# One program part for attention and experts, with two shared tiles behind the last ranks and x stored transposed

## The diff under test

There is one program part. Buffers of the expert half are laid over buffers of the attention half; the weights lie there too, in `wts_s` for the shared expert and `wts` for the eight others. Positions run to `g = 209`. The shared weights are loaded at position 153 and three experts at 163, 181 and 191, the others behind the loop. The table is made at position 197. The normalised x is stored transposed (`xnT_rows`), as attention's router already had it, in place of rows; shared tiles load it in that form and need no `turn_rows`. Two shared tiles run at positions 197 to 204 and store x + shared + bias over `resid`; 14 run behind the routed ones. The 16 closing jobs (gather, add, normalise, store) come behind the routed tiles, each of the first two early ones ahead of a late tile's. Loops over shared tiles are unrolled. Chunks of weights come every 4.75 positions instead of 5. The diff, cut to its core:

```diff
+N_EARLY = 2
+N_LATE = N_SHARED - N_EARLY
-N_TILES = N_ROUTED + N_SHARED
+N_TILES = N_ROUTED + N_LATE
+STORE_XT = (43, 49)
-CHUNK_AT, CHUNK_STEP = -17, 5
-G_FIRST, G_LAST = -33, NPOS * (NB - 1) + 63
+CHUNK_AT = -17
+EARLY_IN = 153
+TABLE = NPOS * (NB - 1) + 57
+EARLY_AT = tuple(range(197, 205))
+G_FIRST, G_LAST = -33, 209
+def early_order():
+    pieces = [("H", 0, 0), ("H", 0, 1)]
+    for m in range(1, N_EARLY):
+        pieces += [("H", m, 0), ("H", m, 1), ("O", m - 1, 0), ("O", m - 1, 1)]
+    return pieces + [("O", N_EARLY - 1, 0), ("O", N_EARLY - 1, 1)]
+JOBS = [job for k in range(N_LATE) for job in
+        ([(k, None)] if k < N_EARLY else []) + [(N_EARLY + k, N_ROUTED + k)]]
...
 SyncE, in the positions:
-                    sp.wait_ge(S("xn_lo"), 2 * c + u + 1)
-                    sp.dma_start(a["xn_rows"][rows, :].rearrange("(t p) d -> p t d", p=P),
-                                 xnh[:, c % 2, pair(u), :, :].rearrange("p t h d -> p t (h d)")).then_inc(S(f"xn_stored{u}"), 16)
+                def store_turned(c, u):
+                    s = 2 * c + u
+                    sp.wait_ge(S("mc_free"), NTH["xn", c, u] + 1)
+                    sp.dma_start(a["xnT_rows"][s * P:(s + 1) * P, :],
+                                 xnT[:, u].rearrange("p k j q -> p (k j q)")).then_inc(S(f"xnT_stored{u}"), 16)
...
+                    if g == EARLY_IN:
+                        load_shared_weights()
+                    if g in (163, 181, 191):
+                        load_expert((163, 181, 191).index(g))
...
 SyncE, behind them:
+                    sp.wait_ge(S(f"scattered{u}"), 16 * TOPK * NTILE // 2)
...
+                sp.wait_ge(S("tb"), 15)
+                for par in range(2):
+                    row = sp.value_load(tab[0:1, 1, par:par + 1], min_val=0, max_val=N_ROWS - TT)
+                    sp.dma_start(xg[:, par, :, :], a["xg_rows"][bass.ds(row, TT), :].rearrange("(p j) d -> p j d", j=2)
+                                 ).then_inc(S(f"gathered{par}"), 16)
+                sp.dma_start(b2bc[:], a["b2all"][0:NE, :].rearrange("e d -> (e d)").partition_broadcast(P)
+                             ).then_inc(S("b2_in"), 16)
+                for e in range(3, NE):
+                    load_expert(e)
...
+                def load_late(i):
+                    s, par = N_EARLY + i - N_ROUTED, i % 2
+                    sp.wait_ge(S("h_done"), (i - 1) * (HC // 2))
+                    sp.dma_start(xgT[:, par].rearrange("p k t -> p (k t)"), a["xnT_rows"][s * P:(s + 1) * P, :]
+                                 ).then_inc(S(f"late_in{par}"), 16)
...
+                load_rest(0)
+                load_rest(1)
+                load_late(N_ROUTED)
+                load_late(N_ROUTED + 1)
+                for i in range(N_ROUTED, N_TILES):
+                    if i + 2 < N_TILES:
+                        load_late(i + 2)
+                    for n in jobs_of(i):
+                        if n >= 1 and n + 1 < N_SHARED:
+                            load_rest(n + 1)
+                        if n >= 1:
+                            store(n - 1)
+                store(N_SHARED - 1)
...
 GpSimd, behind the routed tiles:
+                def gather_routed(n):
+                    s, par = JOBS[n][0], n % 2
+                    if n >= 2:
+                        wait_apart(pool, S, "routed_added", n - 1)
...
+                for n in range(N_SHARED):
+                    gather_routed(n)
+                    if JOBS[n][1] is not None:
+                        biased(n)
+                    if n >= 1:
+                        root(n - 1)
...
 ScalarE, behind the positions:
+                act.wait_ge(S("tb"), 15)
+                hidden(0, 0)
+                load_rows(1, 0)
...
 VectorE, behind the routed tiles:
+                for i in range(N_ROUTED, N_TILES):
+                    if i + 1 < N_TILES:
+                        split_hidden((i + 1) // 2, (i + 1) % 2)
+                    for n in jobs_of(i):
+                        add_routed(n)
+                        if n >= 1:
+                            finish(n - 1)
+                        combine(n)
...
 TensorE, in the positions and behind them:
+                    if g == TABLE:
+                        counted()
+                    for kind, m, q in early_due(g):
+                        if kind == "H":
+                            early_hidden(m, q)
+                        else:
+                            early_output(m, q)
...
                 def step(h, par, i):
-                    if i is None or i + 2 < N_TILES:
-                        turn_rows(h + 1, par, None if i is None else i + 2)
-                    if i is None or i + 1 < N_TILES:
-                        hidden(h + par, 1 - par)
+                    if i is None or i + 2 <= R_LAST:
+                        turn_rows(h + 1, par)
+                    hidden(h + par, 1 - par, i == R_LAST)
                     output(h, par)
 
-                tiles_of(pe, step)
+                routed_tiles(pe, step)
+                for i in range(N_ROUTED, N_TILES):
+                    if i + 1 < N_TILES:
+                        hidden((i + 1) // 2, (i + 1) % 2, True)
+                    output(i // 2, i % 2, True)
```

More of the change, by code:

```diff
@@ L125, with program @@
 NTH = bank_order()
-def attention_block(nc, a, S, keep):
+def program(nc, a, S, keep):
     with ExitStack() as ctx:
@@ L229, in attention_block, with sb, ps @@
         mc = ps("mc", T)
+    with ExitStack() as ctx:
+        def sb(name, shape, dt):
+            return ctx.enter_context(nc.sbuf_tensor(name, shape, dt))
+        def ps(name, cols):
+            return ctx.enter_context(nc.psum_tensor(name, [P, cols], F32))
+        hf = sb("hf", [P, HC, TT], F32)
+        hh = sb("hh", [P, 2, 2, HC, TT], F16)
+        xgT = sb("xgT", [P, 2, 4, TT], F16)
+        yb = sb("yb", [P, 2, 2, D], F32)
+        ob = yb
+        rs = sb("rs", [P, 2, 2, D], F32)
+        b1 = sb("b1", [P, (NE + 1) * HC], F32)
+        b2s = sb("b2s", [P, D], F32)
+        ge = sb("ge", [P, NE, N_SHARED], F32)
+        io_f = sb("io_f", [P, N_ROUTED + N_SHARED], F32)
+        cum = sb("cum", [P, 3, NE], F32)
+        upto = sb("upto", [P, 2, NE, NE], F32)
+        past = sb("past", [1, 2, N_ROUTED, NE], F32)
+        te = sb("te", [1, 4, N_ROUTED], F32)
+        sb("front_rest", [P, (nc.sbuf_bytes_remaining - front_end) // 2], F16)
+        wts_s = sb("wts_s", [P, EW], F16)
+        wts = sb("wts", [P, NE * EW], F16)
+        xg = sb("xg", [P, 2, 2, 2 * D], F16)
+        b2bc = sb("b2bc", [P, NE * D], F32)
+        yk = [xg[:].rearrange("p a j d -> p (a j d)").bitcast(F32), b2bc[:, 0:4 * D]]
+        yk = [v.rearrange("p (k j d) -> p k j d", k=TOPK, j=2) for v in yk]
+        acc = b2bc[:, 4 * D:8 * D].rearrange("p (a j d) -> p a j d", a=2, j=2)
+        yrow = sb("yrow", [P, 2, 2 * NTILE], F32)
+        st = sb("st", [P, 2, 2, 6], F32)
+        mean_var = sb("mean_var", [P, 2, 2, 2], F32)
+        var_eps = sb("var_eps", [P, 2, 2], F32)
+        rstd = sb("rstd_f", [P, 2, 2], F32)
+        tab = keep["tab"]
+        ident = keep["ident"]
+        hb = [ps(f"hb{i}", 512) for i in range(4)]
+        ybank = [ps(f"yb{i}", 512) for i in range(2)]
+        tr = [ps(f"tr{i}", 512) for i in range(2)]
         def steps(step):
@@ L233, in steps, with routed_tiles @@
                 step(g)
+        def routed_tiles(eng, step):
+            step(0, 0, 0)
+            step(0, 1, 1)
+            with eng.Fori(1, (R_LAST - 4) // 2) as h:
+                step(h, 0, None)
+                step(h, 1, None)
+            for i in range(R_LAST - 4, R_LAST + 1):
+                step(i // 2, i % 2, i)
         with nc.Block() as block:
@@ new lines, in load_rest @@
+                def load_rest(n):
+                    s, par = JOBS[n][0], n % 2
+                    if n < 2:
+                        sp.wait_ge(S("e_out"), N_EARLY)
+                        for u in range(2):
+                            sp.wait_ge(S(f"e_stored{u}"), 16 * (N_EARLY // 2))
+                    else:
+                        sp.wait_ge(S("routed_added"), n - 1)
+                    sp.dma_start(rs[:, par, :, :], a["resid"][s * TT:(s + 1) * TT, :].rearrange("(j p) d -> p j d", p=P)
+                                 ).then_inc(S(f"res_in{par}"), 16)
@@ L307, in _ @@
+                store(N_SHARED - 1)
+                for u in range(2):
+                    sp.wait_ge(S(f"out_stored{u}"), 16 * (N_SHARED // 2))
             @block.gpsimd
@@ L410, in step @@
                         scatter(c, t)
-                steps(step)
-                for u in range(2):
-                    pool.wait_ge(S(f"scattered{u}"), 16 * TOPK * NTILE // 2)
+                    for kind, m, q in early_due(g - 1):
+                        if kind == "H" and q == 1:
+                            if m == 0:
+                                pool.wait_ge(S("b2s_in"), 16)
+                            pool.wait_ge(S(f"e_res_in{m % 2}"), 16 * (m // 2 + 1))
```

(162 more changed lines are left out.)

671 lines of the change are left out of this document (266 added, 405 removed).

## The program it belongs to

```python
x = layernorm(x + attention(x))            # 16 heads of 16, RMS norm of q and k, RoPE, causal
normed = x * rsqrt(mean(x * x) + 1e-08) * norm_weight
shared = relu(normed @ sw1 + sb1) @ sw2 + sb2                       # 256 -> 1024 -> 256
scores, idx = top_k(sigmoid(normed @ router_w.T), 2)                # 2 of 8 experts
w = scores / (sum(scores) + 1e-06)
routed = sum over the 2 experts of w * (relu(normed @ ew1 + eb1) @ ew2 + eb2)
out = layernorm(x + shared + routed)
```

## The kernel as it stood

| what | value |
|---|---|
| time, median of 3 runs | 1103.16 us (1102.85 to 1106.84) |
| time of the profiled execution | 1103.69 us |
| span in its profile | 1102.0 us |
| PE busy | 970.0 us (88%) |
| DVE busy | 638.4 us (58%) |
| ACT busy | 618.8 us (56%) |
| POOL busy | 376.7 us (34%) |
| mean granted TensorE clock | 0.952 |
| chain that ended last | PE 54%; issue 1%; DMA 1%; POOL 1%; ACT 1% |

### Profiler output for the unedited kernel

One profiled execution on the slowest core, in us unless ns is written; L12 is line 12 of the kernel. 1 busy time (PEld: TensorE's weight loads), 2 busy tenths in 40 slices (PEclk: granted clock), 3 DMA queues, 4 the chain that ended last, 5 costly groups with the idle time before them and its releaser, 6 DMA issues.

```text
span 1102.0 us, 28184 instructions
## 1 busy us (share of the span) xinstructions
PE 970.0 (88%) x9372; PEld 741.6 (67%) x9373; DVE 638.4 (58%) x1229; ACT 618.8 (56%) x991; POOL 376.7 (34%) x468
## 2 busy tenths in 40 slices
PE   3788998988889885049999999999999999999995
PEld 1444554545445444038989898989898989898984
DVE  6766898889797665333333333333333333788785
ACT  3588897878777872015454545454545454544441
POOL 4554667585767635500000000000000002554544
PEclk9999998999999996569999999999999999999998
DMA  6433344343534533466761111111111212343433
GB/s 188 164 105 134 132 156 156 114 172 128 181 106 167 192 121 116 162 233 218 244 201 57 38 57 39 56 44 51 48 48 48 67 59 70 115 123 116 125 104 87
DMA packets 67016, 130.59 MB, mean 119 GB/s; under 512 B 7808, under 2 KB 36608, under 8 KB 66816
## 3 DMA queue, kind: packets, MB, share of 16 engines
q1 hardware_dynamic: 49568, 92.38, 25.2%
q10 hardware_dynamic: 11232, 20.45, 5.5%
q0 software_dynamic: 6144, 16.79, 5.2%
HBM read 75.59 MB, written 54.00 MB: 118 GB/s over the span
## 4 chain that ended last, share of the span: by engine, by line
PE 54%; issue 1%; DMA 1%; POOL 1%; ACT 1%; ACTq 0%; DVE 0%; POOLq 0%
PE hb L1327 26%; PE yb L1344 25%; PE tr L1307 2%; DMA xg<-xg_rows 1%; POOL yk L1024 0%; ACT hf L1151 0%; ACT hh L1156 0%; ACTq L1126 0%; POOL rs L1032 0%; DVE yb L1263 0%; POOLq L1014 0%; POOL rstd_f L1039 0%; ACTq L1129 0%; ACTq L1151 0%; DVE yidx L1224 0%
## 5 line engine op out<-in xcount | busy, mean ns | idle before, releaser
L1151 ACT ACTIVATE hf<-hb,b 128x256 f32<-128x256 f32 x440 | 181.6, 468 | 335.9 <-PE hb L1327 335.9
L1327 PE MATMUL hb<-xgT,wts 128*128 128x256 f16 x2640 | 300.7, 274 | 0.2 <-issue 0.2
L1344 PE MATMUL yb<-wts,hh 128*128 x2640 | 297.0, 273 | 0.0
L1327 PEld LDWEIGHTS hb<-xgT,wts 128*128 x2640 | 257.8, 99 | 31.0 <-issue 0.7
L1344 PEld LDWEIGHTS yb<-wts,hh 128*128 128x128 f16 x2640 | 258.3, 98 | 29.9
L1208 DVE TENSOR_TENSOR hh<-hf,hh 128x1024 f16<-128x1024 f32 x110 | 135.0, 1228 | 202.0 <-ACT hh L1156 202.0
L1024 POOL DMA_INDIRECT yk<-y_rows,yidx x64 | 62.0, 969 | 523.6 <-issue 470.7
L447 ACT ACTIVATE prob<-slot 128x1024 f32<-128x1024 f32 x160 | 163.0, 1044 | 30.9 <-PE slot L822 30.9
L1156 ACT ACTIVATE hh<-hf 128x1024 f16<-128x1024 f32 x110 | 116.3, 1057 | 3.5
L844 PE MATMUL ma<-wqkv,xTh 128*128 128x512 f16 (+1 forms) x384 | 84.9, 371 | 15.5 <-DVE xTh L547 10.5
L813 PE MATMUL slot<-stk 64*128 64x128 f16 (+3 forms) x512 | 64.8, 312 | 33.7 <-ACT prob L447 15.5
(11 more groups left out here) (160 smaller groups left out, 1120.1 us busy)
## 6 DMA issues: line engine op xcount, KB each, us to landing
stage<-in_w_all SPq DMA_DIRECT2D x36, 512.0 KB, 4.3
w_split<-chunk_hl SPq DMA_DIRECT2D x36, 512.0 KB, 3.1
wts<-w_split SPq DMA_DIRECT2D x18, 1024.0 KB, 5.2
xg<-xg_rows ACTq DMA_DIRECT2D x39, 256.0 KB, 2.7
y_rows<-yb ACTq DMA_DIRECT2D x39, 256.0 KB, 2.1
xTf<-in_xT SPq DMA_DIRECT2D x8, 512.0 KB, 3.6
xin<-in_x SPq DMA_DIRECT2D x8, 512.0 KB, 5.6
resid<-y SPq DMA_DIRECT2D x16, 256.0 KB, 3.2
```

Source lines behind the costliest of these rows:

```text
L1151: act.activation(hf[:, c, :], hb[c // 2][:, (c % 2) * TT:(c % 2) * TT + TT], ACT.Relu, bias=b1[:, bass.ds(e * HC + c, 1)], scale=1.0 / WS) ...
L1327: last = pe.matmul(hb[hc // 2][:, (hc % 2) * TT:(hc % 2) * TT + TT], weights(e, c, w, hc * P, P), xgT[:, par, x * DC + c, :], start=(n == ...
L1344: last = pe.matmul(ybank[par][:, j * D:(j + 1) * D], hh[:, par, x, hc, P * j:P * j + P], weights(e, DC + hc * D // CH, w, hc * D % CH, D), ...
```

## Expected

TensorE, idle from 453 to 475 us, was taken to bound the kernel afterwards, busy for 515 of 515 us. Sum: 1103 - 21 - 7 - 8 - 3 + 4 = 1068 us, range 1056 to 1082 us.

## Measured

Faster: a run takes 2.1% less time than it did.

The changed kernel takes 1080.91 us (median of 10 runs, 1075.82 to 1088.04), the kernel before 1105.14 us (10 runs beside it, 1102.85 to 1106.84). The ratio is 0.979, 95% interval 0.9766 to 0.9814: 24 us, or 2.1%, faster.

A forecast was written before the change was run, and what follows sets the result against it.

The forecast's parts named there:

- both terms (21 and 7 us): On TensorE's full stretch: two shared tiles moved behind the last rank save 21.0 us, 16 needless transpositions 7.2 us.
- the three smaller terms: Routed tiles beginning sooner, gain 8 us; gathers ahead at the end, gain about 3 us; routed-to-shared seam, charge 4 us.
- The first routed tiles: Second routed tile's hidden product, which before ended at 500.85 us, expected at about 493 us: a gain of 8 us.
- the obstacle: At the first routed tiles: tile 2's rows still asked for behind tile 0's ReLU, keeping the gain to 8 us.
- The seam from routed to shared tiles: Gathers wait for all routed rows stored, two extra jobs stand first, x loads queue behind stores: 4 us charged.
- both suspects: At the seam: SyncE's x loads behind result stores, and two extra jobs ahead of first late ones; part of 4 us.
- The end: At the kernel's end gathers run ahead of their tiles, where VectorE had waited 2.71 us: gain about 3 us.
- The forecast's way to a much slower end: Attention half: SyncE's waits for transposed stores delay chunks and x, weight loads slow the tail; 50 us together, 1114 us.

## Review

### Why the direction was right and the size too large

The main cause of the measured 24 us is that TensorE's work left the stretch that TensorE bounds. Two shared tiles, 21.0 us of products, moved into time behind the last rank in which TensorE had been idle. With nearly all of these products left out the kernel took 1081.5 us against 1080.9 us with them, so they are free where they stand now. Another 7.2 us are 16 transpositions that a stored transposed x makes needless; with 14 put back on TensorE in a kernel with fewer waits, TensorE's stretch grew by 5.3 us. From the first routed output product to TensorE's end the traces differ by 17.0 us: 28.2 us of work less, and 10.8 us of waits and slower products more. The forecast had both terms (21 and 7 us), and both hold.

It gave 35 us in all, 11 more than the medians show and 15 more than the 19.6 us between the two traced executions. In these traces the three smaller terms were mis-sized and make up the 15 us, as follows.

The first routed tiles were to be ready 8 us sooner, and were 1.4 us sooner (499.28 against 500.69 us for the first output product). The forecast had named the obstacle, tile 2's rows being asked for behind tile 0's ReLU, and took it as a limit on the gain; in fact it ate nearly all of it. TensorE reached the wait sooner, but the rows, requested at 485.61 us, took 5.02 us to land, against 2.58 us before, with 0.97 MB of expert weights moving beside them in place of 0.05 MB, and TensorE waited 6.78 us. That the weights slowed the rows is not shown. The granted clock was 0.67 over the wait and the product behind it took 7.78 us instead of 5.40. With only the request moved ahead of the ReLU, the wait fell to 2.05 us, the way from attention's last counting matmul to the first output product became 8.0 us shorter, and the kernel took 1076.5 us.

The seam from routed to shared tiles was charged with 4 us and cost 10.8 us: waits of 4.37 and 3.36 us for x, and 3.0 us of slower products behind them, which the forecast had left out. It had named both suspects, SyncE's loads behind stores and the two extra closing jobs (gather, add, normalise, store) of the early tiles. The profile names the first, and the runs point to the second: with the loads moved to another queue the kernel still took 1080.4 us, TensorE then waiting 5.88 us for VectorE's split of the hidden features, behind the same jobs, although the tiles from the first output product on took 3.7 us less in the trace; with the extra jobs moved to the fifth and ninth late tile, and the loads left where they were, it took 1073.0 us. So most of the cost lay in the two extra jobs, and SyncE's order was at most a smaller part of it.

The end was to be 3 us shorter and was 1.2 us shorter. VectorE no longer waited for the last gather, but it came to the last product 1.8 us late, behind the work of the tile before; in the kernel before it had been 3.5 us late.

The forecast's way to a much slower end, an attention half slowed by 50 us, did not happen: attention's last counting matmul started 1.1 us later than before. (Its 1114 us for that case leave out the 4 us of the seam; 1068 and 50 are 1118.)

With tile 2's rows requested earlier and the extra jobs moved back, both at once, the kernel took 1067.3 us: in these two places the missing time had gone. That this is the forecast's 1068 us is partly luck. In that trace the first output product came 11.5 us sooner instead of 8, the seam cost 2.2 us instead of 4, and the end gave nothing instead of 3.

What is not settled: runs of the changed kernel spread over 12 us, those of the kernel before over 4. Attention's last counting matmul alone started between 447.73 and 452.87 us in the profiled executions of the kernels with one program part, and the cause of that was not looked for.

### What to carry to other kernels

Work moved into time in which its engine waits for others can be free, and what that is worth can be priced before the change by the rows of the full stretch that the work leaves; leaving its instructions out afterwards shows whether it was free. The gain of an earlier start is not the idle time in front of it, but what is left up to the next wait: follow each in-order queue to the next request behind it. And where a trace names a late load, ask what the issuing queue and the other engines were doing: when the load alone is moved and the time stays, look for the cause in the chain that held the queue up.

### What the runs showed of the hardware

- Behind waits of 1.25, 1.79 and 2.05 us TensorE's hidden product took 5.41 to 5.45 us (granted clock 1.00 behind the last of these); behind waits of 3.11 to 8.77 us, 6.4 to 8.3 us. Over the product of 6.75 us, behind a wait of 4.37 us, the granted clock was 0.79 on average: it was partly at 1.2 GHz and partly at 2.4 GHz. The fall can come after the wait: in the kernel after, it was 1.00 from 956.30 to 959.68 us, while TensorE waited, 0.50 from 962 to 964 us and 0.97 from 964 us to the end of the product at 966.60. In these traces the longer waits thus cost 1.0 to 2.9 us more than themselves.
- Small VectorE instructions were held beside GpSimd's: in the kernel after, adding epsilon on 128x2 elements took 1.31 us at 964.44 us, while GpSimd's 1.29 us addition ran from 964.43 us, and ended 0.03 us behind it; it took 0.17 us at 1075.28 us, alone. The Trainium skill's "GPSIMD Engine Reference" (Specifications) says that GpSimd shares its SBUF interfaces with VectorE, with contention for VectorE instructions that run in a two-port mode or have two inputs in SBUF. The two rows agree with sharing; which mode the instruction ran in no row shows, and no run took the addition away.
- The same load of 256 KB of rows landed in 2.58 us in the kernel before and in 5.02 us in the kernel after. The DMA queues over the two loads (queue, packets, MB, share of 16 engines), first of the kernel after from 485.6 to 490.6 us, then of the kernel before from 489.6 to 492.2 us; q10 is ScalarE's queue with the rows, q1 SyncE's with the expert weights:

```profile
q1 hardware_dynamic: 238, 0.97, 55.0%
q10 hardware_dynamic: 144, 0.26, 13.6%
```

```profile
q10 hardware_dynamic: 144, 0.26, 39.1%
q1 hardware_dynamic: 11, 0.05, 18.8%
```

  The rows were the same 144 packets; the weights beside them were 0.97 MB instead of 0.05. No run held the weights back, so that they slowed the rows is argued, not shown.
